# Moving the attention steps behind each unit's own two instructions, and adding the residual with VectorE and GpSimd at the output bank

### What is the reference?

```python
def attn(x):                                   # x: 8 x 512 x 128
    q, k, v = split_heads(x @ qkv_w.T + qkv_b) # 16 heads of 8
    k, v = layernorm(k) * kn_g + kn_b, layernorm(v) * vn_g + vn_b
    kv = einsum('bhqd,bhqe->bhde', k, v) / 512 * temperature + attn_bias
    att = merge_heads(einsum('bhqd,bhde->bhqe', q, kv)) + x
    return gelu(att @ p1_w.T + p1_b) @ p2_w.T + p2_b + x

def moe(x):                                    # E = 64 experts of width 64, one shared of width 128
    shared = silu(x @ sg_w.T) * (x @ su_w.T) @ sd_w.T
    scores = sigmoid(x @ gate_w.T) + gate_bias # 8 groups of 8; the best 4 groups stay
    comb = the 6 best of the masked scores, divided by their sum, 0 elsewhere
    h = silu(einsum('th,eih->eti', x, eg_w)) * einsum('th,eih->eti', x, eu_w)
    return shared + einsum('eti,ehi,te->th', h, ed_w, comb)

x = layernorm(x + attn(x))
return layernorm(x + moe(x))
```

### What was edited?

Four things are done.

- Most attention steps of VectorE, ScalarE and GpSimd go to BEHIND, that is behind the unit's own two instructions, and many of them one or two units earlier. The reciprocal square roots are done three instructions at a time (for keys and values) or five and six at a time (for the norms), and not one to three at a time at more places.
- On TensorE the first half of `kv_proj` goes from unit 1 BEHIND to unit 2 AMID, and the steps from `k_t_v` to `router` one unit earlier, some of them to another place in it.
- `residual` is gone from TensorE. `down` begins the sum in `y_ps` itself, after a wait for `ytaken`. VectorE reads the bank and adds the high part of the normed input in one instruction (`take_y`, unit 4 AMID of the next sequence, in place of ScalarE's copy at unit 4 BEHIND), and GpSimd adds the low part (`add_low`, unit 6). The result no longer has its mean over the channels removed by the centring matrix; the down weights and the input, a normed one, have a zero mean already.
- At the end of the last sequence VectorE makes the low parts of two earlier units ahead of the last product and of `scale_last`, and does both additions itself.

```diff
@@ -261,36 +261,35 @@
 
         AHEAD, AMID, BEHIND = range(3)
         PE_AT = dict(
-            turn_weights=(1, AMID), kv_proj_0=(1, BEHIND), q_proj=(3, AMID), kv_proj_1=(2, AMID),
-            k_t_v=(13, AMID), turn_y=(13, BEHIND), attend=(16, AMID), project_1=(18, BEHIND),
-            residual_1=(21, BEHIND), project_2=(21, BEHIND), turn_cen=(22, AMID),
-            turn_xn=(26, AMID), router=(28, BEHIND))
+            turn_weights=(1, AMID), kv_proj_0=(2, AMID), kv_proj_1=(2, AMID), q_proj=(3, AMID),
+            k_t_v=(12, AMID), turn_y=(13, BEHIND), attend=(15, AMID), project_1=(17, BEHIND),
+            residual_1=(20, BEHIND), project_2=(20, BEHIND), turn_cen=(21, AMID),
+            turn_xn=(25, BEHIND), router=(27, BEHIND))
 
         PE_FIRST_AT = dict(
-            PE_AT, turn_weights=(2, AMID), kv_proj_0=(2, AMID), q_proj=(3, BEHIND))
+            PE_AT, turn_weights=(2, AMID), q_proj=(3, BEHIND))
         ACT_AT = dict(
-            split_x=(0, AHEAD), take_weights=(1, AMID), take_y=(4, BEHIND),
-            square_kv_0=(2, BEHIND), square_kv_1=(3, BEHIND), split_q=(4, AMID),
-            split_kn_0=(10, BEHIND), split_kn_1=(11, BEHIND), square_y=(15, AMID),
-            split_kvm=(14, BEHIND), split_att=(16, BEHIND), gelu=(18, AMID), take_cen=(22, AHEAD),
-            square_cen=(22, AMID), norm_1=(25, AMID), split_xn=(26, AMID), norm_2=(28, AHEAD),
-            tanh=(29, AHEAD))
+            split_x=(0, AHEAD), take_weights=(1, AMID), square_kv_0=(2, BEHIND),
+            square_kv_1=(2, BEHIND), split_q=(4, BEHIND),
+            split_kn_0=(8, BEHIND), split_kn_1=(9, BEHIND), split_kvm=(13, AMID),
+            square_y=(14, BEHIND), split_att=(16, AMID), gelu=(17, BEHIND), take_cen=(21, AHEAD),
+            square_cen=(21, BEHIND), norm_1=(24, BEHIND), split_xn=(26, AHEAD),
+            norm_2=(27, BEHIND), tanh=(28, AHEAD))
         POOL_AT = dict(
-            rest_kn=(10, BEHIND))
+            rest_kn=(8, BEHIND))
         DVE_AT = dict(
-            rest_x=(0, AMID), add_bias_0=(1, BEHIND), add_bias_1=(3, AHEAD),
-            sum_squares_0=(3, BEHIND), sum_squares_1=(4, BEHIND), normalise_kv_0=(8, BEHIND),
-            normalise_kv_1=(10, AMID), rest_kn=(11, BEHIND), rest_q=(12, AHEAD),
-            scale_ktv=(13, BEHIND), add_ktv=(13, BEHIND), rest_kvm=(14, AMID), add_x=(16, AMID),
-            rest_att=(16, BEHIND), split_ffn=(18, BEHIND), rest_xn=(27, AHEAD),
-            scores=(28, BEHIND), pick_groups=(29, BEHIND), mask_scores=(29, BEHIND),
-            pick_experts=(30, BEHIND), find_experts=(31, BEHIND), weigh=(32, AHEAD))
-
-        KV_ROOTS = {(5, AMID): (0, 0), (5, BEHIND): (1, 2), (6, AHEAD): (3, 3), (6, AMID): (4, 4),
-                    (6, BEHIND): (5, 5), (7, AMID): (6, 6), (7, BEHIND): (7, 7),
-                    (8, AHEAD): (8, 8), (8, AMID): (9, 9), (8, BEHIND): (10, 10)}
-        LN_ROOTS = {(22, AMID): (0, 0), (22, BEHIND): (1, 3), (23, AMID): (4, 5),
-                    (23, BEHIND): (6, 6), (24, AHEAD): (7, 9), (24, AMID): (10, 10)}
+            rest_x=(0, AMID), add_bias_0=(2, BEHIND), add_bias_1=(3, AHEAD),
+            sum_squares_0=(3, BEHIND), sum_squares_1=(3, BEHIND), normalise_kv_0=(7, BEHIND),
+            normalise_kv_1=(8, BEHIND), rest_kn=(9, BEHIND), rest_q=(10, BEHIND),
+            scale_ktv=(12, BEHIND), add_ktv=(12, BEHIND), rest_kvm=(13, BEHIND),
+            add_x=(15, BEHIND), rest_att=(16, BEHIND), split_ffn=(17, BEHIND),
+            rest_xn=(26, BEHIND), scores=(28, AHEAD), pick_groups=(28, BEHIND),
+            mask_scores=(29, AHEAD), pick_experts=(29, BEHIND), find_experts=(30, BEHIND),
+            weigh=(31, BEHIND))
+
+        KV_ROOTS = {(4, BEHIND): (0, 2), (5, BEHIND): (3, 5), (6, BEHIND): (6, 8),
+                    (7, BEHIND): (9, 10)}
+        LN_ROOTS = {(22, BEHIND): (0, 4), (23, BEHIND): (5, 10)}
 
 
         @block.sync
@@ -360,16 +359,13 @@
                 three(u[:, :], *weights(1, step), xn_hi[side][:, :], xn_lo[side][:, :])\
                     .then_inc(s_up, 1)
 
-            def residual(b, side):
-                wait(pe, s["z"], b)
-                pe.matmul(y_ps[:, :], centre[:, :], xn_hi[side][:, :], start=True, stop=False)
-                pe.matmul(y_ps[:, :], centre[:, :], xn_lo[side][:, :], start=False, stop=False)
-
             def down(b, side, step):
+                if step == 0:
+                    wait(pe, s["ytaken"], b)
                 pe.wait_ge(s_hhi, chunks_done(b, step))
                 pe.wait_ge(s_hlo, chunks_done(b, step))
                 last = three(y_ps[:, :], *weights(2, step), hid_hi[slot(side, step)][:, :],
-                             hid_lo[step % S][:, :], start=False, stop=(step == NS - 1))
+                             hid_lo[step % S][:, :], start=(step == 0), stop=(step == NS - 1))
                 last.then_inc(s_down, 1)
 
 
@@ -527,8 +523,6 @@
 
                     if first and step == LAG:
                         pe.wait_ge(s_wlo, len(PIECES))
-                    if step == LAG:
-                        residual(b, side)
                     if step >= LAG:
                         down(b, side, step - LAG)
                     elif not first:
@@ -601,10 +595,6 @@
                 wait(act, s_scaled, scaled_done(n, 0))
                 act.copy(comb[:, :], A[2][:, :]).then_inc(s["comb"], 1)
 
-            def take_y(b):
-                act.wait_ge(s_down, chunks_done(b, NS - 1))
-                act.copy(z[:, :], y_ps[:, :]).then_inc(s["z"], 1)
-
             def square_y(b):
 
                 act.wait_ge(s["zt"], b + 1)
@@ -695,8 +685,6 @@
                 if ACT_AT["take_weights"] == here:
                     take_weights(b)
                 if not first:
-                    if ACT_AT["take_y"] == here:
-                        take_y(b - 1)
                     if ACT_AT["square_y"] == here:
                         square_y(b - 1)
                     if ACT_AT["norm_2"] == here:
@@ -790,7 +778,6 @@
             batch(NB - 1, 1, False, True)
             for step in range(NS - HI_LAG, NS):
                 hidden_hi(NB - 1, 1, step)
-            take_y(NB - 1)
             square_y(NB - 1)
             norm_2(NB - 1, 2 * NB + 1, NT // 2)
 
@@ -813,10 +800,17 @@
                 t = slice(0, 2)
                 rest(kn_part(t, 1), halves(t), kn_part(t, 0), s["knlo_p"])
 
+            def add_low(b, side):
+                pool.wait_ge(s["ytaken"], b + 1)
+                pool.tensor_tensor(z[:, :], z[:, :], xn_lo[side][:, :], ALU.add)\
+                    .then_inc(s["z"], 1)
+
             def batch(b, side, first, last):
                 n = b + 1
                 for step in range(NS):
 
+                    if step == 6 and not first:
+                        add_low(b - 1, 1 - side)
                     if step >= 1 and not (last and step == NS - 1):
                         scale(b, side, step)
                     here = (step, BEHIND)
@@ -1046,6 +1040,12 @@
                     .then_inc(s["xnlo"], 1)
 
 
+            def take_y(b, side):
+                dve.wait_ge(s_down, chunks_done(b, NS - 1))
+                wait(dve, s["zt"], b)
+                dve.tensor_tensor(z[:, :], y_ps[:, :], xn_hi[side][:, :], ALU.add)\
+                    .then_inc(s["ytaken"], 1)
+
             def hold(which, value):
 
 
@@ -1124,6 +1124,8 @@
 
             def between(b, side, first, last, here):
                 n = b + 1
+                if here == (4, AMID) and not first:
+                    take_y(b - 1, 1 - side)
                 if here in LN_ROOTS:
                     ln_rstds(n, first, last, *LN_ROOTS[here])
                 if last:
@@ -1178,11 +1180,14 @@
             def batch(b, side, first, last):
                 for step in range(NS):
                     between(b, side, first, last, (step, AHEAD))
+                    if last and step == NS - 1:
+                        hidden_lo(b, side, step - LO_LAG)
                     product(b, side, first, step)
+                    between(b, side, first, last, (step, AMID))
                     if last and step == NS - 1:
+                        hidden_lo(b, side, step - LO_LAG + 1)
                         scale_last(b, side, step)
-                    between(b, side, first, last, (step, AMID))
-                    if step >= LO_LAG:
+                    elif step >= LO_LAG:
                         hidden_lo(b, side, step - LO_LAG)
                     elif not first:
                         hidden_lo(b - 1, 1 - side, NS + step - LO_LAG)
@@ -1294,8 +1299,11 @@
                 batch(b, 1, False, False)
                 batch(b + 1, 0, False, False)
             batch(NB - 1, 1, False, True)
-            for step in range(NS - LO_LAG, NS):
+            for step in range(NS - LO_LAG + 1, NS):
                 hidden_lo(NB - 1, 1, step)
+            take_y(NB - 1, 1)
+            dve.wait_ge(s["ytaken"], NB)
+            dve.tensor_tensor(z[:, :], z[:, :], xn_lo[1][:, :], ALU.add).then_inc(s["z"], 1)
```

(2 more changed lines are left out.)

### What did one profiled run look like?

One profiled execution on the slowest core, in us unless ns is written; L12 is line 12 of the kernel. 1 busy time (PEld: TensorE's weight loads), 2 busy tenths in 40 slices (PEclk: granted clock), 3 DMA queues, 4 the chain that ended last, 5 costly groups with the idle time before them and its releaser, 6 DMA issues.

```text
span 712.1 us, 11325 instructions
## 1 busy us (share of the span) xinstructions
PE 673.6 (95%) x3049; PEld 543.5 (76%) x3049; DVE 619.9 (87%) x1253; ACT 424.6 (60%) x867; POOL 457.5 (64%) x287
## 2 busy tenths in 40 slices
PE   7797999999999999989999999999999999999995
PEld 6576788777887778876887778877788768888883
DVE  5887999889888998879988898879988899895684
ACT  4355557565765567645775557655676547755653
POOL 4646677557765576646675567655766577667772
PEclk8998999999999999999999999999999999999999
DMA  5420000000000000100001000100000000000000
GB/s 214 132 87 1 0 16 1 1 1 1 0 31 1 0 1 1 31 0 0 0 1 29 0 0 0 30 2 0 1 0 30 0 0 0 15 1 1 0 16 15
DMA packets 7156, 11.88 MB, mean 17 GB/s; under 512 B 576, under 2 KB 4672, under 8 KB 7104
## 3 DMA queue, kind: packets, MB, share of 16 engines
q1 hardware_dynamic: 6816, 11.04, 4.6%
q10 hardware_dynamic: 288, 0.30, 0.1%
HBM read 9.25 MB, written 2.10 MB: 16 GB/s over the span
## 4 chain that ended last, share of the span: by engine, by line
PE 59%; POOL 15%; issue 13%; DVE 9%; ACT 2%; DMA 1%; DVEq 0%; POOLq 0%; SPq 0%; ACTq 0%
POOL work L806 15%; PE y_ps L331 6%; PE y_ps L333 6%; PE y_ps L332 6%; PE gate_ps L331 5%; PE gate_ps L332 5%; PE up_ps L331 5%; PE gate_ps L333 5%; PE up_ps L333 5%; PE up_ps L332 5%; PE a_ps L331 1%; PE a_ps L333 1%; PE a_ps L332 1%; DVE hid_lo L902 1%; DVE work L887 1%
## 5 line engine op out<-in xcount | busy, mean ns | idle before, releaser
L806 POOL TENSOR_TENSOR work<-work,comb 128x512 f32<-128x512 f32 x255 | 412.4, 1628 | 215.4 <-DVE work L887 211.3
L902 DVE TENSOR_TENSOR hid_lo<-work,hid_hi 128x512 fp32r<-128x512 f32 x264 | 255.9, 970 | 0.0
L587 ACT ACTIVATE work<-gate_ps 128x512 f32<-128x512 f32 x248 | 149.2, 602 | 154.1 <-PE gate_ps L333 153.2
L887 DVE TENSOR_TENSOR work<-work,up_ps 128x512 f32<-128x512 f32 x248 | 169.1, 682 | 47.4 <-ACT work L587 27.9
L597 ACT CAST hid_hi<-work 128x512 fp32r<-128x512 f32 x264 | 163.6, 620 | 23.4 <-POOL work L806 22.1
L331 PE MATMUL y_ps<-hid_hi,moe_hi 128*128 128x512 f32 x264 | 106.8, 405 | 6.6 <-ACT hid_hi L597 5.6
L333 PE MATMUL y_ps<-hid_hi,moe_lo 128*128 128x512 f32 x264 | 104.4, 395 | 0.0
L332 PE MATMUL y_ps<-hid_lo,moe_hi 128*128 128x512 f32 x264 | 103.3, 391 | 0.0
L331 PE MATMUL gate_ps<-xn_hi,moe_hi 128*128 128x512 f32 x248 | 99.0, 399 | 0.0
L331 PE MATMUL up_ps<-xn_hi,moe_hi 128*128 128x512 f32 x248 | 98.7, 398 | 0.0
L332 PE MATMUL gate_ps<-xn_lo,moe_hi 128*128 128x512 f32 x248 | 98.6, 398 | 0.0
(11 more groups left out here) (180 smaller groups left out, 868.1 us busy)
## 6 DMA issues: line engine op xcount, KB each, us to landing
work<-moe_w_in SPq DMA_DIRECT2D x9, 704.0 KB, 4.1
xt<-x_t_in SPq DMA_DIRECT2D x8, 256.0 KB, 2.7
out<-z_out SPq DMA_DIRECT2D x8, 256.0 KB, 2.2
shared<-proj_in SPq DMA_DIRECT2D x1, 352.0 KB, 3.0
row<-rows_in ACTq DMA_DIRECT2D x1, 288.0 KB, 6.0
col<-cols_in ACTq DMA_DIRECT2D x1, 7.0 KB, 3.2
```

Source lines behind the costliest of these rows:

```text
L587: act.activation(silu[step % S], banks(side, step)[0][:, :], ACT.Silu)\
L806: pool.tensor_tensor(hid[k], hid[k], comb[:, :], ALU.mult).then_inc(s_scaled, 1)
L887: dve.tensor_tensor(hid[slot(side, step)], silu[step % S], banks(side, step)[1][:, :], ALU.mult).then_inc(s_prod, 1)
L902: dve.tensor_tensor(hid_lo[step % S][:, :], hid[k], hid_hi[k][:, :], ALU.subtract)\
```

### How long did it take before?

| what | value |
|---|---|
| time, median of 3 | 711.47 us (710.38 to 713.67) |
| the profiled execution's own time | 713.85 us |
| its span in the profile | 712.1 us |
| TensorE busy (PE) | 673.6 us, 95% |
| VectorE busy (DVE) | 619.9 us, 87% |
| GpSimd busy (POOL) | 457.5 us, 64% |
| ScalarE busy (ACT) | 424.6 us, 60% |
| GpSimd `scale`, mean of one | 1628 ns |
| VectorE `hidden_lo`, mean of one | 970 ns |

### Faster or slower?

The kernel now needs 0.66% less time.

| kernel | median | ratio to before, 95% interval | a usual sequence in the trace |
|---|---|---|---|
| before | 711.36 us | 1 | 81.6 us |
| changed | 707.16 us | 0.9934 (0.9911 to 0.9956) | 80.9 us |

A forecast was written before the change was run, and what follows sets the result against it. TensorE was taken to bound the kernel where the change acts. 3.7 us for the residual matmuls plus 7 us for gaps make 10.7 us off 711.5 us, so 701 us, with a range of 691 to 711 us.

The forecast's parts named there:

- TensorE bounds the kernel: Where the change acts, TensorE's matmuls start 0.23 us apart without a gap, so time is its work plus few gaps.
- The residual matmuls leave TensorE's path: Two residual matmuls take 0.46 us in each of eight sequences, so 3.7 us leave TensorE's path; called the certain part.
- the work in their place: One VectorE and one GpSimd instruction for each sequence replace the residual matmuls and lie beside TensorE's path.
- The end of the kernel: About even: a gap ahead of the last down products closes, and two additions in a row replace one copy.
- The gaps: TensorE's waits for x, a hidden part and keys, 3.2 us in one sequence; 1.0 us for each of seven, 7 us.
- the consumer moving later and the producer sooner: First projection a unit later; keys' low parts two units earlier, their consumer one; waits for x and keys should mostly go.
- The way to the other side that was named: First down product waits in VectorE's full queue, root groups lengthen: 1.5 us in eight sequences, 12 us, about 720; slower 0.12.

### Why was the prediction wrong: two errors in opposite directions?

The forecast was 701 us (691 to 711), as 711.5 less 3.7 us for two residual matmuls in each sequence and less 7 us for gaps on TensorE. Measured were 707.16 us against 711.36 us before. The time lies in the range, but the gain is 4.2 us and not 10.5, and both terms behind it were badly off, in opposite directions. That the time is in the range is luck.

**The main cause.** The new order of the attention steps is worth far more than was forecast, and the moved residual, forecast as a gain, is a loss. With the order alone the kernel took 694.9 us, 17.4 us less than before. With the residual part alone it took 720.7 us, 8.4 us more than before. Together they leave a gain of 0.7%. The greater part of both effects has one source: what VectorE does between a unit's product (with up) and its `hidden_lo`, the subtraction that makes the low part of a unit's hidden values, and whether GpSimd is at work when `hidden_lo` starts. Started ahead of GpSimd's multiplication by the expert weights, `hidden_lo` takes 0.68 us; started into it, up to 1.8 us.

**TensorE bounds the kernel: right.** In every trace its matmuls follow each other at 0.23 us, and what a kernel gained or lost shows as gaps between them.

**The residual matmuls leave TensorE's path: right in size, 0.46 us a sequence. That the work in their place, one VectorE and one GpSimd instruction, lies beside that path: this step failed.** VectorE has next to no room at units 4 to 8 (3.93 of 4.00 us busy in one stretch there before, 3.86 after). In a usual sequence of the changed kernel TensorE waits 0.24 us for the output bank that VectorE reads and 0.17 us for a product of VectorE; with the order alone neither wait is there, although VectorE is as busy (3.86 to 3.93 of 4.00 us). The added instructions cost more than their own length, too. VectorE's addition stands between product and `hidden_lo` at unit 4; GpSimd's multiplication, which the product releases, then starts first, and `hidden_lo` takes 1.40 us in place of 0.68 us. GpSimd's own addition at unit 6 runs when `hidden_lo` starts and makes it 1.58 us. Without VectorE's addition (ScalarE copying the bank instead) the changed kernel took 700.3 us, 6.9 us less, and the wait for the bank is gone; without GpSimd's it took 702.3 us, 4.8 us less, and the wait for a product is gone. A sequence takes 80.9 us with the residual on these engines and 79.0 us with it on TensorE, although TensorE then works 0.46 us more. The end of the kernel was called about even, because a gap ahead of the last down products closes; but the last matmul comes no sooner behind the last Silu (5.5 us in both kernels), and the second addition in a row costs 0.8 us.

**The gaps: the right ones, but the 7 us were too little.** The three waits of TensorE that the prediction named (for x, for a hidden part, for the keys; 3.2 us in the sequence looked at) all closed. They were counted at 1.0 us for each sequence. With the order alone a usual sequence fell from 81.6 to 79.0 us, so the term was 2.6 us, and more in the two sequences that begin where the program's loop turns. The prediction argued from the consumer moving later and the producer sooner. That holds for x: with nothing changed but half of the first projection, moved from behind unit 1 to the middle of unit 2 (not a whole unit, as the prediction has it), and its bias, the kernel took 706.5 us, 5.8 us less. It missed the larger part. With nothing changed but the reciprocal square roots for keys and values, put behind `hidden_lo` at the same units and none sooner, the kernel took 697.3 us, 14.9 us less: `hidden_lo` at these four units fell from 1.8 to 0.68 us, and TensorE's waits for a hidden part and for the keys were gone from a usual sequence. VectorE's busy time fell by 38 us with the whole order, without one instruction less. The row that told this was the mean of `hidden_lo` on the page before, 970 ns, for an operation whose shortest runs take 0.68 us.

**New gaps.** The changed kernel waits 0.4 to 0.8 us at the attention's matmul and 0.6 us at the first projection behind it in each sequence. These two were moved forward by a whole unit, what feeds them by half a unit or not at all. One of the feeding instructions, the low part of the keys' and values' product, also went from ahead of `hidden_lo` to behind it, into GpSimd's multiplication: it took 0.28 us before and 1.38 us after, and ends 0.10 us ahead of the attention's matmul. With one of the two additions taken out the gaps are as large as with both (0.43 and 0.60 us in a usual sequence); with the order alone the first is gone there and the second is 0.41 us. So the moved residual adds to them, and does not make them by itself. With both moved back by half a unit and the GELU and its split behind them, the changed kernel took 698.7 us, and the gaps did not come back elsewhere.

**The way to the other side that was named** (the residual's VectorE instruction in a full queue, 12 us) is right in size for the moved residual: 12 to 13 us on top of the new order. In mechanism it is right in part: the wait of a sequence's first down product for VectorE, which it named, is 0.24 us of the 2 us that the moved residual costs a usual sequence, and the long `hidden_lo` were not foreseen. The outcome was not slower, as the gaps went as well.

What stays open: the parts do not add up exactly. The later first projection (5.8 us) and the roots behind (14.9 us) together make 3.3 us more than the whole order (17.4 us). The order brings its own waits at the attention's matmul and at the first projection, which neither part has: in the trace of the order alone they add up to about 4 us over the eight sequences, an estimate of what is missing. No run tested it; the order alone with these two steps moved back was not tried. Taking the bank behind `hidden_lo`, or the additions in a part of the sequence where VectorE has room, was not tried either.

### What carries over to other kernels?

Before moving work to an engine "beside the path", look at how full that engine is in the stretch where the work lands, and what its neighbour instructions will overlap there; one instruction of 0.68 us cost a sequence over 1 us here. When a group's mean is well above its shortest run (970 against 680 ns), find what the long ones have in common before anything else: here one table that put other work behind them was worth 14.9 us. Look then at what has been moved, since an instruction of the same kind can become the long one in its turn, as `kvm_lo` did. When steps are moved forward, move a consumer no farther than what feeds it.

### What did the runs show of the hardware?

`hidden_lo` on VectorE reads both of its inputs from SBUF, and so do the multiplication and the addition on GpSimd. The one that starts second waits for the other. Started during a GpSimd instruction, `hidden_lo` ended 0.54 us after that instruction's end (317.99 + 1.80 against 317.96 + 1.29), 0.56 us (393.10 + 1.40 against 392.66 + 1.28) and 0.55 us (397.92 + 1.58 against 397.65 + 1.30), though it had 0.8 to 1.3 us left to wait. Over all such starts that the traces list one by one it is 0.53 to 0.56 us in the kernel before and 0.54 to 0.64 us in the changed one. Started 0.16 us ahead, it took 0.68 us, and GpSimd's multiplication 1.68 in place of 1.28 us. VectorE's addition that reads the output bank and one tensor in SBUF took its 0.68 us although GpSimd's multiplication started in the midst of it.

The Trainium skill, SBUF — State Buffer, section Who interferes with whom, says that a VectorE instruction with two SBUF inputs contends with a GpSimd instruction that reads SBUF, and that the order of issue decides which of the two blocks. The trace agrees: by the order of their starts it was `hidden_lo` that took 1.80 us or GpSimd's multiplication that took 1.68 us.

The granted clock was 0.73 on average in the stretch of 4 us that held TensorE's wait of 1.81 us for x; with that wait gone it was 1.00 in the stretch that answers to it.
